# Fusion of image tokens, attention and a routed expert layer: the x of the first two superblocks gathered on PE, and expert loads unrolled

## The chip, the cores and the metric

The kernel runs on 1 core of one Trainium2 chip. The metric is the device time of one execution in microseconds, as the median of the runs. The trace comes from one profiled execution, whose own time stands in the table below.

## The reference

Two images of 64x64 with 3 channels are cut into patches of 1, 2 and 4 pixels, put in Hilbert order, embedded at three levels, and joined with 32 text tokens: 2 x 288 = 576 tokens of width 192. A layer norm, linear attention and an MLP follow. Then comes a routed expert layer, which is where the change lies:

```python
scores = jax.nn.softmax(xt @ gate_w.T, axis=-1)        # 576 x 32
topk_w, topk_idx = jax.lax.top_k(scores, 2)
topk_w = topk_w / (topk_w.sum(-1, keepdims=True) + 1e-20)
h = gelu(jnp.einsum('nd,edh->enh', xt, W1) + b1[:, None, :])   # 192 -> 512
h = gelu(jnp.einsum('enh,ehg->eng', h, W2) + b2[:, None, :])   # 512 -> 512
z = jnp.einsum('eng,egb->enb', h, W3) + b3[:, None, :]         # 512 -> 64
out_all = jnp.einsum('enb,ebo->eno', z, Wl) + bl[:, None, :]   # 64 -> 192
```

Each token's two experts are picked from `out_all`, weighted and added. All arithmetic is in float32; the 32 experts' weights are about 1.6 MB each.

## The kernel before, in words

One program has five instruction streams, SP, POOL, DVE, ACT and PE, which meet at semaphores. Up to about 133 us it computes tokens, attention, MLP, layer norm and routing (DVE lines 681 to 780). From there on the expert layer runs.

**Superblocks.** The 1152 token-expert pairs are sorted by expert into groups of 32 rows, one expert a group (a lane); four lanes make a superblock of 128 rows, called a block below. In this run there are 14. The rows lie in a DRAM buffer `rows` (`expert_rows`), zeroed at the start. DVE works out each pair's row number (`dest`, line 745) and, after that, the schedule: lane to number of loads (`number_of`), lane to place in the ring (`slot_of`), load to expert, place and freeing block (`load_of`), count of blocks (`total`), and the table of owners for the biases (`owner_T`, line 780). POOL scatters the normed tokens into `rows` with 12 indirect DMAs, six chunks of 96 tokens with two experts each (line 448).

**Weights.** SP loads experts into a ring of 9 places in SBUF (`ring`). Six experts are loaded early, with constant addresses (line 320, `load_expert` with six DMAs on lines 274 to 281). After the schedule, `load_next` reads expert, place and freeing block from `load_of` into registers (line 310), waits until the W2, W3 and Wl copies of that block are done (line 316), and issues the six DMAs. Loads run in a loop over pairs (line 332); between two of them SP waits for the landing of the load before and raises `s_kl` (`tell_loaded`, line 307). In this run there are 30 loads, 24 of them after the schedule. The engines copy each block's weights out of the ring into a working area: ACT copies W1 (line 975) and part of W2, DVE the rest of W2 (line 798) and W3 (line 811), POOL Wl (line 461). Each waits for `s_kl` first, and reads its places from `slot_of`.

**x of a block.** SP loads `bx` of block 1 from `rows` when all 12 scatters have landed (lines 328, 329). PE turns it with two transposes into PSUM bank 4 (`turn_block`, line 1294), ACT copies it to `bxT` (`copy_x`, line 957) and issues the load of the next block's `bx` (line 952).

**A block on PE.** `to_next_block` (line 1389) does W1 of the block after (line 1308), turns h2 of this one (line 1316), turns the x of the one after that, turns h1, then W3, the biases, W2 (line 1334) and Wl (line 1369). ACT applies gelu; its loop `fetch_w1` copies W1 two blocks ahead, also for blocks past the last. DVE's loop copies the turned h2, h1 and z, and W2 one block further ahead, also once past the last. `bh1` and `bh2`, the outputs of the two gelus, share the room of `norm`, which the scatter reads. `keep_warm` (line 1067) issues matmuls on the identity whose results nobody reads. POOL stores each block's output to `rows` (line 468); at the end it gathers the two rows of each token (line 501), DVE weights and adds them, and SP stores the output (line 340).

The order of PE ahead of the first block:

```python
pe.wait_ge(s_eb, 1)
pe.wait_ge(s_own_c, 1)
nb = blocks(pe)
keep_warm(32, 7)
turn_block(1)
keep_warm(3, 7)
w1_block(1)
turn_block(2)
```

## Time and profile before

| | us |
|---|---|
| median of 3 runs (lowest to highest) | 354.75 (352.35 to 357.11) |
| the profiled execution's own time | 353.34 |
| its span, first to last instruction | 351.7 |
| busy on PE, DVE, ACT, POOL | 246.2, 189.1, 151.0, 118.1 |
| granted clock of PE, mean share | 0.862 |
| moved by DMA | 59.08 MB |

All stretches below count from the start of the span; the profiled execution's own time is 1.6 us longer than its span. The engines overlap, so their busy times don't add up. A line of a timeline gives start, duration, engine, line, operation, the tiles it writes and reads, and in brackets how long the engine sat idle before it and what released it. SPq, ACTq and POOLq are the engines' own sequencers, which also issue DMAs.

### The profile page before, as it was taken

The numbers are of one execution on the slowest core, as the hardware profiler recorded it, in microseconds if no ns is written. First come the engines' busy times: TensorE is split into PE (matmuls) and PEld (weight loads), VectorE is DVE, ScalarE is ACT, GpSimd is POOL, SyncE is SP. The second block draws the span as 40 slices with busy tenths as digits, with TensorE's granted clock in tenths as the row PEclk, the third lists the DMA queues.
The fourth block names the chain that finished last, engine by engine and source line by source line (L and its number), as shares of the span: only waits on it lengthen the run. The fifth ranks groups of instructions, "written<-read, shape, count | busy, mean of one in ns | idle before, by whom it ended". The sixth has DMA issues, their size and how long they took to land.

```text
span 351.7 us, 7691 instructions
## 1 busy us (share of the span) xinstructions
PE 246.2 (70%) x2144; PEld 148.6 (42%) x2144; DVE 189.1 (54%) x532; ACT 151.0 (43%) x266; POOL 118.1 (34%) x219
## 2 busy tenths in 40 slices
PE   1999987988999612916999999998290297996000
PEld 1766764577789511902333333333040043332000
DVE  5898157558214686500686777774430455776031
ACT  3569201411440001704697777881710749873000
POOL 8993062005911106700033333333101003333471
PEclk9999998999999955766899999999587579998555
DMA  2436069995000001777879877897887888400031
GB/s 25 65 87 163 2 196 323 327 328 161 0 2 3 0 0 43 233 248 231 275 240 267 293 242 226 264 307 226 251 299 234 259 286 255 164 22 11 28 87 48
DMA packets 31748, 59.08 MB, mean 168 GB/s; under 512 B 9666, under 2 KB 20952, under 8 KB 27892
## 3 DMA queue, kind: packets, MB, share of 16 engines
q1 hardware_dynamic: 26372, 51.59, 47.0%
q0 software_dynamic: 3200, 5.83, 6.2%
q10 hardware_dynamic: 2160, 1.48, 1.5%
q8 instruction: 7, 0.11, 0.1%
q14 instruction: 9, 0.07, 0.1%
HBM read 54.21 MB, written 4.67 MB: 167 GB/s over the span
## 4 chain that ended last, share of the span: by engine, by line
PE 31%; issue 18%; SPq 17%; DVE 10%; POOL 9%; DMA 7%; ACT 4%; ACTq 2%; POOLq 1%; DVEq 0%
PE bank L1334 7%; SPq L310 4%; PE bank L1254 3%; DMA bx<-expert_rows 3%; PE bank L1262 3%; SPq L276 3%; DVE arena L550 3%; POOL arena L501 3%; DVE arena L546 3%; PE bank L1308 3%; POOL expert_rows L448 2%; SPq L281 2%; SPq L280 2%; PE bank L1194 2%; PE bank L1186 2%
## 5 line engine op out<-in xcount | busy, mean ns | idle before, releaser
L975 ACT COPY arena<-arena 97x1024 f32 x60 | 59.9, 1055 | 33.6 <-SPq L307 31.7
L798 DVE COPY arena<-arena 128x1024 f32 x90 | 59.3, 727 | 23.1 <-SPq L307 17.1
L1334 PE MATMUL bank<-arena,an_room 128*32 128x512 f32 x448 | 54.8, 607 | 0.5 <-DVE an_room L784 0.5
L461 POOL COPY arena<-arena 65x192 f32 x56 | 30.1, 577 | 71.1 <-PE bank L1369 71.1
L1308 PE MATMUL bank<-arena,bxT 96*32 96x512 f32 (+1 forms) x224 | 31.5, 686 | 23.6 <-ACT arena L975 23.6
L784 DVE COPY an_room<-bank 128x256 f32<-128x256 f32 x56 | 21.1, 419 | 35.7 <-PE bank L1316 35.6
L1067 PE MATMUL bank<-ident 128*128 128x128 f32 x210 | 29.3, 299 | 3.7 <-issue 3.7
L1067 PEld LDWEIGHTS bank<-ident 128*128 128x128 f32 x210 | 27.8, 212 | 5.0 <-issue 4.7
L1094 PE MATMUL bank<-arena 128*128 128x192 f32 x84 | 20.2, 372 | 4.6 <-ACT arena L891 2.4
L1308 PEld LDWEIGHTS bank<-arena,bxT 96*32 96x32 f32 (+1 forms) x224 | 7.6, 120 | 36.5 <-issue 35.9
L1334 PEld LDWEIGHTS bank<-arena,an_room 128*32 128x32 f32 x448 | 12.8, 110 | 22.9 <-issue 21.1
L468 POOL DMA_DIRECT2D expert_rows<-by x14 | 7.7, 547 | 43.7 <-ACT by L996 43.7
L404 POOL TENSOR_SCALAR var_e<-mv 96x3 f32<-96x3 f32 x6 | 1.6, 260 | 59.3 <-DVE mv L657 27.7
L1316 PE MATMUL bank<-ident,norm_room 128*128 128x128 f32 x112 | 20.1, 303 | 0.3 <-ACT norm_room L971 0.3
L1316 PEld LDWEIGHTS bank<-ident,norm_room 128*128 128x128 f32 x112 | 12.8, 150 | 15.0 <-issue 13.2
L448 POOL DMA_INDIRECT expert_rows<-norm_room,dest x12 | 11.5, 956 | 21.6 <-DVEq L746 18.2
L823 DVE COPY bzT<-bank 64x128 f32<-64x128 f32 x14 | 4.0, 283 | 27.2 <-PE bank L1359 27.2
L1094 PEld LDWEIGHTS bank<-arena 128*128 128x128 f32 x84 | 14.8, 209 | 8.7 <-ACT arena L891 3.0
L983 ACT COPY arena<-arena 128x1024 f32 x15 | 15.7, 1046 | 4.7 <-PE bank L1334 4.7
L988 ACT COPY arena<-arena 128x1024 f32 x14 | 14.6, 1046 | 0.0
L971 ACT ACTIVATE norm_room<-bank 128x256 f32<-128x256 f32 x28 | 9.2, 379 | 10.7 <-PE bank L1334 10.7
L1294 PE MATMUL bank<-ident,bx 128*96 128x128 f32 x30 | 6.5, 301 | 10.2 <-DMA bx<-expert_rows 10.2
(270 smaller groups left out, 427.3 us busy)
## 6 DMA issues: line engine op xcount, KB each, us to landing
arena<-in_L_ffn_W_dram SPq DMA_DIRECT2D x30, 1024.0 KB
arena<-in_L_ffn_W_dram SPq DMA_DIRECT2D x30, 384.0 KB
arena<-in_L_ffn_W_dram SPq DMA_DIRECT2D x30, 128.0 KB
expert_rows<-arena SPq DMA_DIRECT2D x1, 1920.0 KB, 8.4
arena<-in_L_ffn_Wl_dram SPq DMA_DIRECT2D x30, 48.0 KB
bx<-expert_rows ACTq DMA_DIRECT2D x15, 96.0 KB, 3.1
expert_rows<-by POOLq DMA_DIRECT2D x14, 96.0 KB, 3.4
arena<-in_L_attn_fc_w_dram POOLq DMA_DIRECT2D x2, 576.0 KB, 5.4
```

Source lines behind the costliest of these rows:

```text
L448: pool.indirect_dma_start(out=rows[:, :], out_offset=bass.IndirectOffsetOnAxis(ap=dest[:, c, k:k + 1], axis=0), in_=norm[:, c, :], in_offs ...
L461: ins = pool.tensor_copy(work_wl[:, j, :], ring[0:BOT + 1, bass.ds(found[j], 1), WL_AT:WL_AT + D].rearrange("p o f -> p (o f)"))
L784: dve.tensor_copy(dst[:, 2 * g:2 * g + 2, :], src[:, g * 2 * SLOTS:(g + 1) * 2 * SLOTS].rearrange("p (k s) -> p k s", k=2)).then_inc(done[ ...
L798: return dve.tensor_copy(work_w2[:, j, 2 * g:2 * g + 2, :].rearrange("p k f -> p (k f)"), ring[:, bass.ds(found[j], 1), W2_AT + g * 1024:W ...
L975: return act.copy(work_w1[:, j, :, :].rearrange("p k f -> p (k f)"), ring[0:DH + 1, bass.ds(found[j], 1), W1_AT:W1_AT + 2 * EHID].rearrang ...
L983: act.copy(work_w2[:, j, 0:2, :].rearrange("p k f -> p (k f)"), ring[:, bass.ds(found[j], 1), W2_AT:W2_AT + 1024].rearrange("p o f -> p (o ...
L988: act.copy(work_w2[:, j, 2:4, :].rearrange("p k f -> p (k f)"), ring[:, bass.ds(found, 1), W2_AT + 1024:W2_AT + 2048].rearrange("p o f -> ...
L1067: pe.matmul(bank[free][:, 0:128], ident[:, :], ident[:, :], start=True, stop=True)
L1094: ins = pe.matmul(bank[6 + i % 2][:, kk * D:(kk + 1) * D], hot[:, g % 2, (k + kk) * 128:(k + kk + 1) * 128], rows, start=True, stop=True)
L1308: ins = pe.matmul(bank[0][lane(j), :], bxT[0:r, k, lane(j)], work_w1[0:r, j, k, :], start=(k == 0), stop=(k == 1))
L1316: ins = pe.transpose(to[:, k * SLOTS:(k + 1) * SLOTS], hidden[:, k, :], ident[:, :])
L1334: ins = pe.matmul(bank[1][lane(j), :], bh1T[:, k, lane(j)], work_w2[:, j, k, :], start=False, stop=(k == 3))
```

## The change

The x of blocks 1 and 2 no longer goes through `rows`. DVE builds one-hot rows `hot_slot` (token by slot, for the 256 slots of both blocks) from `dest_f`, and PE multiplies the normed tokens with them: 12 matmuls a block, into bank 4 for block 1 and bank 7 for block 2. The scatter still runs, for the blocks from 3 on; its last four DMAs stand behind the spreading of the owners. SP loads `bx` of block 3 first, inside its series of loads. `hot_slot` lies where the working copies of W3 and Wl come later, so those wait for the gathers. `bh1` gets a buffer of its own, and ACT waits for the scatter ahead of gelu 2 of block 1, which overwrites `norm`. SP's loads after the schedule are 26 straight pieces (32 loads in all) with a constant place, two loads' registers read at once, and one wait in place of three; for that, POOL waits for the W2 and W3 copies ahead of its Wl copy. The loops of DVE and ACT end a block or two sooner, and the rest is written out without copies for blocks past the last. The gelu table is loaded right behind the softmax's exponent. The early places of loads (`load_no`) are no longer computed.

```diff
@@ sync
-            def load_next(k, pair):
+            def next_pair(k):
                 _, found = nc.values_load_multi_w_load_instructions(
-                    load_of[0:1, bass.ds(pair * 2 + k, 1), :].rearrange("p o t -> p (o t)"), [mybir.EngineType.SP], min_val=0, max_val=E - 1)
-                e, s, spent = found
-                s = nc.s_assert_within(s, 0, WBUF - 1, skip_runtime_bounds_check_because="a load's number modulo the length of the ring")
-                for copied in (s_w2e, s_w3c, s_wlc):
-                    sp.wait_ge(copied, spent)
-                    sp.nop(nofuse=True)
-                load_expert(sp, e, s, s_ld[k])
+                    load_of[0:1, k:k + 2, :].rearrange("p o t -> p (o t)"), [mybir.EngineType.SP], min_val=0, max_val=E - 1)
+                return found[0:2], found[2:4]
...
-            load_next(0, EARLY // 2)
-            load_next(1, EARLY // 2)
-            sp.wait_ge(s_sc, 16 * 2 * NC)
-            sp.dma_start(bx[:, :], rows[SLOTS:2 * SLOTS, :]).then_inc(s_xl, 16)
-            tell_loaded(0, EARLY // 2 + 1)
-            pairs = sp.value_load(total[0:1, 1:2], min_val=EARLY // 2 + 2, max_val=E // 2)
-            with sp.Fori(EARLY // 2 + 1, pairs) as pair:
-                load_next(0, pair)
-                tell_loaded(1, pair)
-                load_next(1, pair)
-                tell_loaded(0, sp.snap(pair + 1))
-            tell_loaded(1, pairs)
+            pair = next_pair(EARLY)
+            for k in range(EARLY, E):
+                expert, spent = pair[k % 2]
+                sp.wait_ge(s_wlc, spent)
+                sp.nop(nofuse=True)
+                load_expert(sp, expert, k % WBUF, s_ld[k % 2])
+                if k == EARLY + 2:
+                    sp.wait_ge(s_sc, 16 * 2 * NC)
+                    sp.dma_start(bx[:, :], rows[3 * SLOTS:4 * SLOTS, :]).then_inc(s_xl, 16)
+                if k % 2 == 1 and k + 1 < E:
+                    pair = next_pair(k + 1)
+                if k > EARLY:
+                    tell_loaded(k - 1)
+            tell_loaded(E - 1)
@@ gpsimd, fetch_wl and ahead of the loop
+                pool.wait_ge(s_w2e, b1 + 1)
+                pool.nop(nofuse=True)
+                pool.wait_ge(s_w3c, b1 + 1)
+                pool.nop(nofuse=True)
                 pool.wait_ge(s_wl, b1)
...
+            pool.wait_ge(s_dest, 1)
+            pool.wait_ge(s_zd, 16)
+            scatter_tokens(range(NC - 2))
             pool.wait_ge(s_sched, 1)
             pool.wait_ge(s_own_c, 1)
+            spread_owners(1, 0)
+            scatter_tokens(range(NC - 2, NC))
             nb = blocks(pool)
-            spread_owners(1, 0)
+            pool.wait_ge(s_xt, 2)
             fetch_wl(1, 0)
@@ vector, behind the owner table
+            dve.wait_ge(s_row, 1)
+            for c in range(NC):
+                last = dve.tensor_scalar(hot_slot[:, c, :], slot_row[:, :], dest_f[:, c, 0:1], None, ALU.is_equal)
+            link(last)
+            for c in range(NC):
+                dve.scalar_tensor_tensor(out=hot_slot[:, c, :], in0=slot_row[:, :], scalar=dest_f[:, c, 1:2], in1=hot_slot[:, c, :],
+                                         op0=ALU.is_equal, op1=ALU.add).then_inc(s_hs, 1)
...
+            dve.wait_ge(s_xt, 2)
             fetch_w3(found)
...
-            with dve.Fori(0, nb - 1) as b:
+            with dve.Fori(0, nb - 2) as b:
...
+            copy_h2(most)
+            copy_h1(nb)
+            copy_z(most)
+            fetch_w3(found)
+            copy_zT(most)
             copy_h2(nb)
@@ scalar
-            copy_x(1)
+            copy_x(1, bank[4])
...
-            copy_x(2)
+            copy_x(2, bank[7])
...
+            act.wait_ge(s_sc, 16 * 2 * NC)
             gelu_2(1)
@@ tensor
+            def gather_block(i, to):
+                for k in range(2):
+                    for c in range(NC):
+                        if i == 0 and k == 0:
+                            pe.wait_ge(s_hs, c + 1)
+                        ins = pe.matmul(to[0:DH, k * SLOTS:(k + 1) * SLOTS], norm[:, c, k * DH:(k + 1) * DH],
+                                        hot_slot[:, c, i * SLOTS:(i + 1) * SLOTS], start=(c == 0), stop=(c == NC - 1))
+                ins.then_inc(s_xt, 1)
...
             pe.wait_ge(s_eb, 1)
+            keep_warm(12, 3)
             pe.wait_ge(s_own_c, 1)
+            gather_block(0, bank[4])
+            gather_block(1, bank[7])
+            pe.wait_ge(s_sched, 1)
             nb = blocks(pe)
-            keep_warm(32, 7)
-            turn_block(1)
-            keep_warm(3, 7)
+            keep_warm(6, 3)
             w1_block(1)
-            turn_block(2)
```

## Rows read from the trace of the kernel before

**Rows 1.** The page, the chain that ended last: share of the span by engine.

```profile
PE 31%; issue 18%; SPq 17%; DVE 10%; POOL 9%; DMA 7%; ACT 4%; ACTq 2%; POOLq 1%; DVEq 0%
```

**Rows 2.** The timeline of POOL (start us, us, engine, line, op, tiles, count, idle before).

```profile
141.17 0.92 POOL L448 DMA_INDIRECT expert_rows<-norm_room,dest  x1 [0.30 <-issue]
142.40 0.97 POOL L448 DMA_INDIRECT expert_rows<-norm_room,dest  x1 [0.30 <-issue]
...
148.68 1.20 POOL L461 COPY arena<-arena 65x192 f32 x4
...
208.85 2.40 POOL L461 COPY arena<-arena 65x192 f32 x4 [5.11 <-PE bank L1369]
```

**Rows 3.** The chain of waits, 147 to 166 us (start us, us, what).

```profile
147.51 4.91 DMA expert_rows<-norm_room,dest
...
152.47 5.14 DMA bx<-expert_rows
...
158.48 6.68 DMA bx<-expert_rows
```

**Rows 4.** The timeline of PE, 159 to 175 us.

```profile
159.58 3.30 PE L1308 MATMUL bank<-arena,bxT 96*32 96x512 f32 x16
...
171.90 1.90 PE L1308 MATMUL bank<-arena,bxT 96*32 96x512 f32 x16
...
174.23 0.38 PE L1294 MATMUL bank<-ident,bx 128*96 128x128 f32 x2
```

**Rows 5.** Waits, 205 to 292 us: us in total, times, longest us.

```profile
ACT arena L975 <- SPq L307: 31.7, 4, 16.9
```

**Rows 6.** The timeline of ACT, near 287 us.

```profile
287.51 1.04 ACT L975 COPY arena<-arena 97x1024 f32 x1 [3.91 <-SPq L307]
```

**Rows 7.** The timeline of SP: DMAs of early loads, of the 17th and the 29th.

```profile
64.66 0.36 SPq L274 DMA_DIRECT2D arena<-in_L_ffn_W_dram  x1
...
67.21 0.44 SPq L281 DMA_DIRECT2D arena<-in_L_ffn_bl_dram  x1
...
74.74 0.36 SPq L274 DMA_DIRECT2D arena<-in_L_ffn_W_dram  x1
...
211.50 0.35 SPq L274 DMA_DIRECT2D arena<-in_L_ffn_W_dram  x1
...
214.95 0.57 SPq L281 DMA_DIRECT2D arena<-in_L_ffn_bl_dram  x1
...
289.80 0.35 SPq L274 DMA_DIRECT2D arena<-in_L_ffn_W_dram  x1
```

**Rows 8.** Line 310 on SP, 211 to 292 us: ns min/median/max, first and last start.

```profile
L310 SPq TENSOR_LOAD <-load_of x12: 834/838/1057, 215.8 to 287.8; - x12
```

**Rows 9.** The timeline of all engines, 318 to 321 us.

```profile
318.23 4.00 DVE L798 COPY arena<-arena 128x1024 f32 x6
...
320.39 0.68 PE L1316 MATMUL bank<-ident,norm_room 128*128 128x128 f32 x4 [0.33 <-ACT norm_room L971]
```

**Rows 10.** The timeline of DVE, near 139 us.

```profile
138.63 0.25 DVE L780 CAST owner_T<-bank 96x96 bf16<-96x96 f32 x1 [0.15 <-DVE slot_of L532]
```

**Rows 11.** Groups by line and shape on DVE: busy us, mean ns of one.

```profile
L858 DVE SCALAR_TENSOR_TENSOR norm_room<-arena,tw,h 96x192 f32<-96x192 f32 x6 | 2.5, 414 | 17.0 <-DMA arena<-expert_rows,dest 17.0
...
L605 DVE TENSOR_SCALAR arena<-arena 96x288 f32<-96x288 f32 x4 | 1.2, 306 | 1.3 <-ACT arena L926 1.3
```

**Rows 12.** Line 1067 by stretch: busy us (count), granted clock, DMA share, GB/s.

```profile
140.00:142.00 2.00, 2.00 (x9) 2.00 (x10) 0.50 0.27 78
...
146.00:148.00 2.00, 2.00 (x21) 2.00 (x20) 1.00 0.95 322
```

**Rows 13.** The timeline of ACT, near 140 us.

```profile
139.58 1.28 ACT L1001 ACT_TABLE_LOAD   x1 [18.18 <-issue]
```

**Rows 14.** All engines by stretch, with granted clock, DMA share and GB/s.

```profile
52.00:80.00 28.00, 24.41 (x138) 17.05 (x137) 17.02 (x57) 6.09 (x20) 2.81 (x8) 0.94 1.04 324
...
211.50:290.00 78.50, 52.77 (x582) 21.42 (x580) 37.46 (x92) 39.80 (x64) 15.13 (x32) 0.83 0.83 263
```

More of the change, by code:

```diff
@@ L441, in _, with scatter_tokens @@
                 rstd(r1, mv[:, :, 1], 1e-5, b).then_inc(s_r, 1)
-            pool.wait_ge(s_dest, 1)
-            pool.wait_ge(s_zd, 16)
-            for c in range(NC):
-                for k in range(2):
-                    pool.indirect_dma_start(out=rows[:, :], out_offset=bass.IndirectOffsetOnAxis(ap=dest[:, c, k:k + 1], axis=0),
-                                            in_=norm[:, c, :], in_offset=None).then_inc(s_sc, 16)
+            pool.iota(slot_row[:, :], [[1, 2 * SLOTS]], base=SLOTS, channel_multiplier=0,
+                      allow_small_or_imprecise_dtypes=True).then_inc(s_row, 1)
+            def scatter_tokens(chunks):
+                for c in chunks:
+                    for k in range(2):
+                        pool.indirect_dma_start(out=rows[:, :], out_offset=bass.IndirectOffsetOnAxis(ap=dest[:, c, k:k + 1], axis=0),
+                                                in_=norm[:, c, :], in_offset=None).then_inc(s_sc, 16)
             def spread_owners(b1, at):
@@ L850, in _ @@
                 fetch_w2(found[LANES:], after, 1, s_w2b)
+            found = slots(mybir.EngineType.DVE, dve.snap(most * LANES), LANES)
+            copy_h2(most)
[3 more added lines that the diff above has]
+            copy_zT(most)
             copy_h2(nb)
@@ L1025, in fetch_w1 @@
                 gelu_1(act.snap(b1 + 1))
-                if last is not None:
-                    copy_y(last)
+                copy_y(y_of)
                 await_weights(act, number)
                 copy_w1(found[1:], 0)
-                copy_x(act.snap(b1 + 2))
+                copy_x_and_load(act.snap(b1 + 2))
                 for j in range(1, LANES):
@@ L1047, in _ @@
             copy_w2_last(found, 2)
-            with act.Fori(1, most) as last:
-                b1 = act.snap(last + 1)
-                at = act.snap(last * LANES + 2 * LANES)
-                fetch_w1(b1, at, last)
+            with act.Fori(1, last_but_two) as before_b1:
+                fetch_w1(act.snap(before_b1 + 1), act.snap(before_b1 * LANES + 2 * LANES), before_b1)
+            found = slots(mybir.EngineType.Activation, act.snap(most * LANES + LANES - 1), 1)
+            gelu_2(most)
+            fetch_w2_second(found[0])
+            gelu_1(nb)
+            copy_y(last_but_two)
             gelu_2(nb)
@@ L1054, in _ @@
             copy_y(nb)
-            act.wait_ge(s_xl, nb * 16 + 32)
+            act.wait_ge(s_xl, most * 16)
             act.nop(nofuse=True)
@@ L1286, in _, with turn_block @@
             pe.transpose(bank[7][0:3 * E, 0:TC], owner[:, :, :].rearrange("p r e -> p (r e)"), ident[0:TC, 0:TC]).then_inc(s_own_T, 1)
-            pe.wait_ge(s_sched, 1)
-            def turn_block(b1):
-                pe.wait_ge(s_xl, b1 * 16)
+            def gather_block(i, to):
+                for k in range(2):
+                    for c in range(NC):
[4 more added lines that the diff above has]
+                ins.then_inc(s_xt, 1)
+            def turn_block(loads):
+                pe.wait_ge(s_xl, loads * 16)
                 pe.nop(nofuse=True)
@@ L1387, in _, with to_next_block @@
             w2_half(1, 1)
-            def to_next_block(b1, after, later):
+            def to_next_block(b1, after):
                 w1_block(after)
                 turn_hidden(b1, bh2, s_h2, bank[3], s_t2)
-                turn_block(later)
+                turn_block(b1)
                 turn_hidden(after, bh1, s_h1, bank[2], s_t1)
```

64 lines of the change are left out of this document (32 added, 32 removed).

## The prediction

> **What bounds the kernel now.** Read the split of the span first, then who waited for whom, then the chain of waits stretch by stretch. No engine is busy throughout: the chain that ended last lies 31% on PE, 17% on SP's sequencer, 7% on DMA [rows 1]. It has three parts that the diff touches.
>
> *The start of the experts.* Twelve indirect DMAs scatter the tokens, one every 1.23 to 1.28 us; the seventh starts at 141.17, the eighth at 142.40 [rows 2], so the first near 133.6, when the row numbers are known. From the twelfth, 4.91 us pass until they have landed, 5.14 until bx of superblock 1 is loaded, and after its x is copied 6.68 more until superblock 2's is [rows 3]. So block 1's W1 matmuls start at 159.58 and block 2's at 171.90 [rows 4]. The first six experts' weights have lain in the ring all the while.
>
> *The middle.* A block costs 9.31 us when nothing is missing. Between 205 and 292 us ACT waited 31.7 us in 4 waits for SP to say that weights are loaded [rows 5]; the last ended at 287.51 [rows 6]. SP issues a load, tells the one before, and goes on. The 17th load begins at 211.50, the 29th at 289.80: (289.80-211.50)/12 = 6.53 us each [rows 7]. Telling the 27th, right after the 28th's issue, is what let ACT go at 287.51. SP itself never waits for a landing there: it is occupied with issuing. The six DMAs take 4.02 us (211.50 to 214.95+0.57), and the other 2.5 us are register loads, waits and the loop; reading the register triple alone takes 0.84 [rows 7, 8]. The 17th load could not begin sooner, because it overwrites the 8th load's place, which POOL's Wl copy of block 5 (208.85, 2.40 us long) gives free [rows 2, 7].
>
> *The tail.* DVE copies W2 for a block that does not exist from 318.23 for 4.0 us, while PE's last transposes, done from 320.39 on, wait to be copied [rows 9].
>
> **The change part by part.**
>
> *Start.* DVE's owner table is copied at 138.63+0.25 [rows 10]. The schedule loses two or three tiny operations (-0.2, neglected). Then six TENSOR_SCALARs and six SCALAR_TENSOR_TENSORs of 96x256 build the one-hots. Nearest rows: 0.306 us for 96x288 and 0.414 for 96x192 [rows 11]; scaled, 0.29 and 0.48, so 6 x 0.77 = 4.6 us, ending at 143.5, the first chunk ready at 141.2. Behind them on DVE wait the W2 copies of block 1, 4.6 us later than before (ending near 150.4) and needed about 154: hidden, with 3 to 4 us of cover.
>
> PE adds 24 matmuls of 128 columns. The same size in the old warm-up ran at 9 records in 2 us under a granted clock of 0.50 and 21 records in 2 us at 1.00, two records a matmul: 0.44 or 0.19 us [rows 12]. Those two levels are 1.2 and 2.4 GHz; the old warm-up began at 140.0, was at 0.50 until 144 and at 1.00 from 146. Now twelve warm-up matmuls (5.3 us at the low level) begin at 136.4, when PE has turned the owners, and the gather follows at once, so I take the high level from about 142. The first six follow DVE to 144.0; 18 more at 0.2 end at 147.6; reading the block count takes PE about 1.1 us, six warm-ups 1.2: W1 of block 1 starts at 150.0. At the low level throughout it is 155.5. ACT is not later: its table load (1.28 us at 139.58) moves to an idle place [rows 13], so its six weight copies end near 146 and x is copied by 147.
>
> From W1 of block 1 to W1 of block 2 took 12.3 us [rows 4]. Of these, 2.1 to 2.4 were the wait for bx of block 2, which is gone, and the W1 and first W2 matmuls ran at the low clock (3.30 instead of 1.90, and 1 us in W2). What is late next is ACT: gelu, four W1 copies, copy of x, some 7.4 us after 151.9's matmuls began at 150.0. So block 2 starts between 157.5 and 159.5, against 171.90: I take 13 us earlier.
>
> bx of block 3 now comes from SP after the scatter. Scatter chunks 5 and 6 come after the owners are spread, 0.9 us later; the last lands near 153, bx 5.1 later at 158.2, behind the ninth expert. PE wants it 2.3 us into block 2's step (174.23-171.90), near 161 [rows 4]: hidden by about 3 us. DVE's W3 and POOL's Wl copies wait for both gathers (147.6) and are needed after 155. ACT's gelu 2 waits for the scatter, 153, and comes at 159. All hidden.
>
> *Stream.* Loads are unrolled with a constant place, one freeing wait instead of three, two loads' registers read at once and no loop branch. SP's cost per load: with all addresses constant the six DMAs took 2.99 us (64.66 to 67.21+0.44), with both ends computed 4.02 [rows 7]; one computed end I put halfway, 3.5. Of the other 2.5, half the register reads, one wait and the tell remain, 1.3: 4.8 us, bounds 3.1 and 6.5. Then DMA sets the pace. In the early stretch two loads were in flight and a load came every 5.04 us (64.66 to 74.74 is two) at a DMA share of 1.04; between 211.5 and 290 the share was 0.83 [rows 7, 14]. Squeezing 6.53 by 0.83/1.04 gives 5.2; with block traffic closer together, 5.3. Lower end 5.0, upper 6.5.
>
> The 17th load still starts when block 5 is copied, so it shifts with the start. From there the 27th was told 287.5-211.5 = 76.0 us later. New: ten spacings of 5.3 plus 8 to 10 us for a load to land (10.1 with two in flight, [rows 7]): 62. Gain 14. The wait does not go away; block 11 still waits some 12 us for its weights. POOL's new waits on W2 and W3 copies precede its wait for PE's Wl matmuls, which themselves need both: nothing. Two more loads (32 instead of 30) end about 15 us before the output stores: nothing.
>
> *Tail.* Without the W2 copies, DVE copies h2 at 320.8 instead of 322.2: 1.4 us. ACT's surplus W1 copies lay beside PE: nothing.
>
> Sum against the profiled execution, 353.34 us (span 351.7 and 1.6 around it): 353.3 - 13 - 14 - 1.4 = 325. The median of the runs shown, 354.75, is 1.4 above it; I predict 326.
>
> **Where a page speaks otherwise.** SBUF — State Buffer, "Who interferes with whom", of the Trainium skill says that a VectorE operation in a mode that uses both ports shuts GpSimd out for its whole length, descriptor writing too; that would be the late scatter below. The scatter DMA beside DVE's W2 copies took 0.97 us, the one before it, with DVE idle, 0.92 [rows 2]: the trace agrees at most for POOL's own copies. DMA: Bandwidth & Descriptors, "Bandwidth", of the skill puts the limit from HBM at about 358 GB/s for one core; a load of 1.6 MB would then take an estimated 4.6 us and SP would set the pace, as in the first rival. The early stretch shows 324 GB/s, lower.
>
> **The rivals.**
> - *SP sets the pace at 4.8.* Ten spacings save 5 us more: 320. For: 5.04 with constants is itself a wait for landings. Against: share 1.04 at 324 GB/s [rows 14] looks full.
> - *The clock stays low.* If the gather, fed by DVE, doesn't count as steady work, block 2 starts at 164, not 159: 331. For: the clock was 0.50 for the first 4 us of the warm-up [rows 12].
> - *The scatter is late.* Twelve DVE operations block POOL's descriptors for 4.6 us; bx of block 3 comes at 163 instead of 161: 328. For: POOL's Wl copies took 1.20 with DVE idle, 2.40 beside its W2 copies [rows 2]. Against: 0.97 for a scatter DMA beside them.
> - *The stream keeps 6.5.* If the register work stays or the landings limit, only start and tail are won: 339. With a low clock too, 345: within 2%.
> - *Slower.* SP's straight program of 26 loads must be fetched over the DMA engines that the weights fill. Ten spacings decide: above 6.53+14.4/10 = 8.0 us a load it is slower than before, above 8.7 by over 2% (at 9, 363). For: nothing fetched the loop's body anew. Against: the six straight loads at the start issued without a gap at share 1.04 [rows 7, 14].
>
> **How the numbers follow.** Forecast 0.57, SP's pace 0.12, low clock 0.09, late scatter 0.05, stream unchanged 0.09, both 0.04, slower 0.04. The range runs from 317 (5.0 a load and the clock high) to 339 (stream unchanged), leaving out about 0.12. Faster by over 2% (below 347.7), which is about what a measurement of this kernel can tell from no change: 0.92; same 0.04; slower 0.04.
>
> **What would show it.** W1 of block 1 near 150 and of block 2 near 159, granted clock 1.0 there, PE's two waits for bx ahead of them gone. Loads after the 17th 5.3 us apart, with SP now waiting for landings, and a share near 1.0. ACT still waiting for weights before block 11, about 12 us, and hardly before block 10. h2 copied right after the last transposes. Wrong would be: spacing above 6, gaps between SP's DMA issues, W1 of block 1 after 156, or bx of block 3 holding up PE.

## The result and the profile after

The changed kernel takes 344.0 us (median of 4 executions, 339.77 to 344.38) against 354.94 for the kernel before (4 executions, 352.35 to 357.11): a ratio of 0.967, 95% interval 0.957 to 0.977. It is faster, by 11 us where 29 were forecast, and slower than the whole range of 317 to 339. The profiled execution took 343.85 us with a span of 342.2, against 351.7 before.

Later, beside the last experiments, the same kernel was measured again: 337.0 us (median of 6, 332.32 to 346.4), ratio 0.939 [0.932, 0.947]. The intervals leave out executions more than 1.5% above the fastest of their kernel, so they are narrower than this spread. Over all ten the median is 339.7 us, just above the range; the second median lies inside it. The kernel before stayed between 352.0 and 359.1 in all its runs.

**The start came as forecast, and was half lost again one block later.** The first view is PE's timeline of the changed kernel (start, length, operation, in brackets the idle time before it and what ended it); it answers to [rows 4]. The second is block 3's W1 in the kernel before.

```profile
148.78 1.93 PE L1339 MATMUL bank<-arena,bxT 96*32 96x512 f32 x16
...
156.67 1.91 PE L1339 MATMUL bank<-arena,bxT 96*32 96x512 f32 x16
158.51 0.66 PE L1347 MATMUL bank<-ident,norm_room 128*128 128x128 f32 x4
164.37 0.63 PE L1325 MATMUL bank<-ident,bx 128*96 128x128 f32 x2 [5.21 <-DMA bx<-expert_rows]
...
172.82 1.47 PE L1339 MATMUL bank<-arena,bxT 96*32 96x512 f32 x12
```
```profile
180.27 1.91 PE L1308 MATMUL bank<-arena,bxT 96*32 96x512 f32 x16
```

W1 (L1339) of block 1 starts at 148.78 and of block 2 at 156.67, 15.2 us before the 171.90 of before; the granted clock is 1.00 from 140 to 158 us. Then PE stands still for 5.21 us until bx of block 3 is there, and block 3 starts at 172.82, only 7.5 us earlier than its 180.27 in the trace of before. SP's sequencer and the chain of waits show why (start, length; L277 is a load's first DMA, L332 the load of bx):

```profile
140.92 0.38 SPq L277 DMA_DIRECT2D arena<-in_L_ffn_W_dram  x1
...
144.78 0.35 SPq L277 DMA_DIRECT2D arena<-in_L_ffn_W_dram  x1
...
151.80 0.36 SPq L277 DMA_DIRECT2D arena<-in_L_ffn_W_dram  x1
...
156.06 0.35 SPq L332 DMA_DIRECT2D bx<-expert_rows  x1
...
204.29 0.36 SPq L277 DMA_DIRECT2D arena<-in_L_ffn_W_dram  x1
...
208.15 0.64 SPq L277 DMA_DIRECT2D arena<-in_L_ffn_W_dram  x1
...
273.08 0.34 SPq L277 DMA_DIRECT2D arena<-in_L_ffn_W_dram  x1
```

```profile
148.85 7.19 DMA expert_rows<-norm_room,dest
156.06 8.18 DMA bx<-expert_rows
```

The third computed load (a load after the schedule) goes out at 151.80, when the first has landed. SP then waits for the scatter. The scatter's last DMA, issued at 148.85, has landed only at 156.06, 7.19 us later; it took 4.91 before [rows 3]. At once bx goes out, and its 96 KB need 8.18 us beside two loads of weights; it took 5.14 before [rows 3]. So the two transfers became slower by 2.3 and 3.0 us.

**The stream of loads hardly quickened.** SP became cheap: from the 17th load to the 18th, which waits for no landing, 208.15 - 204.29 = 3.9 us. But from the 18th to the 28th the loads come 6.5 us apart ((273.08 - 208.15)/10 = 6.49; 6.53 before, [rows 7]), since SP now waits for them to land: between 205 and 292 us 13 times, for 19.6 us in all. So ACT waits for weights almost as long as before (31.3 us in 4 waits; 31.7 in 4, [rows 5]). In the same stretch, SP's waits for landings and ACT's for weights (total, times, longest), and the end of ACT's last one, which answers to [rows 6]:

```profile
SPq L310 <- DMA arena<-in_L_ffn_bl_dram: 19.6, 13, 2.9
```
```profile
ACT arena L1000 <- SPq L310: 31.3, 4, 16.7
```
```profile
278.99 1.04 ACT L1000 COPY arena<-arena 97x1024 f32 x1 [2.88 <-SPq L310]
```

The windows of the changed kernel (busy time of each engine, then granted clock, DMA share, GB/s) stand beside [rows 14]:

```profile
52.00:80.00 28.00, 24.41 (x139) 17.25 (x138) 16.68 (x55) 6.08 (x20) 3.07 (x9) 0.94 1.04 325
211.50:290.00 78.50, 52.03 (x572) 21.35 (x564) 37.05 (x91) 42.10 (x69) 16.51 (x35) 0.85 0.97 272
258.00:266.00 8.00, 0.00 (x0) 0.00 (x0) 0.00 (x0) 0.00 (x0) 0.46 (x2) 0.76 0.96 271
```

The DMA share rose from 0.83 to 0.97 and the rate only from 263 to 272 GB/s: the engines are busier with almost the same bytes. In the third window PE, DVE and ACT do nothing at all and the rate is still 271, so their work is not what slows the DMA there.

In the second measurement the profiled execution (339.68 us) had the same start, with its 17th load at 204.30, but a quicker stream:

```profile
211.50:290.00 78.50, 58.14 (x618) 23.91 (x610) 42.30 (x100) 46.37 (x77) 20.35 (x39) 0.85 1.03 292
```
```profile
273.21 1.04 ACT L1000 COPY arena<-arena 97x1024 f32 x1 [3.38 <-SPq L310]
```

It moved 292 GB/s in place of 272, and ACT's last wait ended 273.21 - 204.30 = 68.9 us after the 17th load. The same kernel thus needs 74.7 us for this stretch in one execution and 68.9 in another, against 76.0 before and 62 forecast.

**The tail** gave what it should. DVE copies h2 right after PE's transposes, where [rows 9] had 4 us of W2 copies first:

```profile
312.60 0.69 PE L1347 MATMUL bank<-ident,norm_room 128*128 128x128 f32 x4 [0.33 <-ACT norm_room L996]
...
313.40 0.76 DVE L797 COPY an_room<-bank 128x256 f32<-128x256 f32 x2 [2.94 <-PE bank L1347]
```

In one sum, for the first profiled execution against the one of before: -7.2 us up to the 17th load (211.50 to 204.29), -1.3 from there to ACT's last wait (76.0 to 74.7), +0.7 in the last blocks (a new wait for bx, below), -1.7 in the tail: -9.5, as the spans have it.

### The profile page after: what moved, and what is told of

Read it like the earlier page. It is cut to its first block, busy times and chain, and to the rows that moved or that the text cites. A ratio compares the mean times of both kernels' runs of the same rounds, so it can differ in the third digit from the quotient of the medians.

```text
span 342.2 us, 7593 instructions
## 1 busy us (share of the span) xinstructions
PE 245.1 (72%) x2154; PEld 148.2 (43%) x2154; DVE 187.6 (55%) x530; ACT 146.0 (43%) x260; POOL 117.8 (34%) x219
## 4 chain that ended last, share of the span: by engine, by line
PE 34%; DMA 25%; DVE 15%; issue 8%; POOL 6%; SPq 5%; ACT 3%; ACTq 1%; POOLq 1%; DVEq 0%
DMA arena<-in_L_ffn_bl_dram 16%; PE bank L1365 6%; DMA bx<-expert_rows 5%; PE bank L1279 3%; PE bank L1287 3%; DVE arena L558 3%; POOL arena L510 3%; DVE arena L554 3%; PE bank L1219 2%; PE bank L1092 2%; DMA expert_rows<-norm_room,dest 2%; PE bank L1317 2%; PE bank L1211 2%; PE bank L1339 2%; PE bank L1119 2%
## 5 line engine op out<-in xcount | busy, mean ns | idle before, releaser
L1000 ACT COPY arena<-arena 97x1024 f32 x56 | 55.8, 1052 | 49.4 <-SPq L310 31.7
L811 DVE COPY arena<-arena 128x1024 f32 x84 | 55.3, 727 | 19.9 <-SPq L310 16.9
L465 POOL COPY arena<-arena 65x192 f32 x56 | 28.9, 556 | 79.7 <-PE bank L1400 73.7
L1339 PE MATMUL bank<-arena,bxT 96*32 96x512 f32 (+1 forms) x224 | 30.2, 660 | 22.7 <-ACT arena L1000 22.7
L1092 PE MATMUL bank<-ident 128*128 128x128 f32 x176 | 23.7, 289 | 0.0
L1092 PEld LDWEIGHTS bank<-ident 128*128 128x128 f32 x176 | 22.3, 204 | 1.0 <-issue 0.7
L1339 PEld LDWEIGHTS bank<-arena,bxT 96*32 96x32 f32 (+1 forms) x224 | 7.4, 117 | 34.8 <-issue 34.1
L1008 ACT COPY arena<-arena 128x1024 f32 x14 | 14.6, 1045 | 4.2 <-PE bank L1365 4.1
L1013 ACT COPY arena<-arena 128x1024 f32 x14 | 14.6, 1045 | 0.0
L989 ACT ACTIVATE bh<-bank 128x256 f32<-128x256 f32 x28 | 9.2, 381 | 10.2 <-PE bank L1339 10.0
L824 DVE COPY arena<-arena 128x256 f32 x56 | 13.3, 299 | 0.0
L510 POOL DMA_INDIRECT arena<-expert_rows,dest x12 | 11.1, 928 | 5.6 <-issue 3.4
```

Source lines behind the costliest of these rows:

```text
L465: ins = pool.tensor_copy(work_wl[:, j, :], ring[0:BOT + 1, bass.ds(found[j], 1), WL_AT:WL_AT + D].rearrange("p o f -> p (o f)"))
L510: pool.indirect_dma_start(out=picked_y[c][:, k, :], out_offset=None, in_=rows[:, :], in_offset=bass.IndirectOffsetOnAxis(ap=dest[:, c, k:k ...
L811: return dve.tensor_copy(work_w2[:, j, 2 * g:2 * g + 2, :].rearrange("p k f -> p (k f)"), ring[:, bass.ds(found[j], 1), W2_AT + g * 1024:W ...
L824: ins = dve.tensor_copy(work_w3[:, j, :, :].rearrange("p k f -> p (k f)"), ring[:, bass.ds(found[j], 1), W3_AT:W3_AT + 4 * BOT].rearrange( ...
L1000: return act.copy(work_w1[:, j, :, :].rearrange("p k f -> p (k f)"), ring[0:DH + 1, bass.ds(found[j], 1), W1_AT:W1_AT + 2 * EHID].rearrang ...
L1008: act.copy(work_w2[:, j, 0:2, :].rearrange("p k f -> p (k f)"), ring[:, bass.ds(found[j], 1), W2_AT:W2_AT + 1024].rearrange("p o f -> p (o ...
```

## The experiments

Line numbers in the diffs are left out, and "..." stands for lines that are not shown; "after" is the changed kernel in its first profile.

**Is it the addresses, the source, or the stretch?** One run takes constant sources everywhere, and for the first loads other experts than for the later ones.

```diff
-                load_expert(sp, k, k, s_ld[k % 2])
+                load_expert(sp, 26 + k, k, s_ld[k % 2])
...
-                load_expert(sp, expert, k % WBUF, s_ld[k % 2])
+                load_expert(sp, k % EARLY, k % WBUF, s_ld[k % 2])
```

> The first six loads take the constant experts 26 to 31 and every later load the constant expert k modulo 6, so the later blocks multiply by other experts' weights; the waits, the sizes and the number of loads are those of the changed kernel. Read: the spacing of the first loads (6 of them, from about 52 to 80 us) and of the loads from the 17th on, and what the DMA engines moved there. Theory E, addresses from a register make the later loads slow: both stretches at about 5.0 us a load and 325 GB/s, so the last 13 loads take some 15 us less. Theory B, where an expert's weights lie in the DRAM sets the rate: the first six at 6.4 us, the later ones at 5.0. Theory P, it is the stretch of the kernel and not the source (other traffic on the engines, or the pacing of the two loads in flight): the first six at 5.0 us, the later ones at 6.4 as they are, 264 to 277 GB/s.

```profile
52.00:80.00 28.00, 24.40 (x125) 16.52 (x124) 15.67 (x50) 5.78 (x19) 2.60 (x7) 0.88 1.04 328
211.50:290.00 78.50, 55.06 (x593) 22.74 (x595) 38.54 (x95) 43.43 (x70) 15.52 (x34) 0.83 0.99 278
```

Early 328 GB/s, late 278, the loads from the 18th on 6.25 us apart ((294.9 - 207.4)/14). So theory P holds: addresses from registers and the place of the experts in DRAM are not the cause. What is left is the stretch, or what has gone before it.

**Is it the stage of the blocks?** Eight more loads ahead of the first six make 14 in a row, before any block runs.

```diff
+            for k in range(8):
+                load_expert(sp, k % EARLY, k % EARLY, s_ld[k % 2])
+                if k:
+                    sp.wait_ge(s_ld[(k - 1) % 2], ((k - 1) // 2 + 1) * 16 * LOAD_DMAS)
             for k in range(EARLY):
...
```

> Ahead of its six first loads SP makes eight more of the same six experts into the same six slots, paced alike, so that 14 loads run without a pause from 47 us on, in the stage where the six ran at 4.8 to 5.1 us each; only W of experts 0 to 5 is read, and the later stream is left as it is. Theory A, a stream of loads slows the longer it runs without the queue being emptied: from about the 8th load the spacing is 5.8 us or more and an 8192-byte packet takes 400 ns or more, though no block runs yet. Theory P, it is the stage of the blocks that slows it (copies, the traffic of bx and by): all 14 loads at 4.8 to 5.2 us, 345 to 380 ns a packet.

SP's first DMA of some of the 14 loads, the windows, and two stretches of 1.5 us of the DMA's own view, the first at the second load's W2 (61.5 to 63 us), the second later in the same stream (107.5 to 109):

```profile
65.11 0.34 SPq L277 DMA_DIRECT2D arena<-in_L_ffn_W_dram  x1
...
70.18 0.34 SPq L277 DMA_DIRECT2D arena<-in_L_ffn_W_dram  x1
...
86.78 0.34 SPq L277 DMA_DIRECT2D arena<-in_L_ffn_W_dram  x1
...
117.16 0.34 SPq L277 DMA_DIRECT2D arena<-in_L_ffn_W_dram  x1
...
123.50 0.34 SPq L277 DMA_DIRECT2D arena<-in_L_ffn_W_dram  x1
```
```profile
52.00:80.00 28.00, 24.39 (x140) 18.00 (x140) 16.41 (x55) 6.09 (x20) 3.10 (x9) 0.94 1.03 321
85.00:125.00 40.00, 33.61 (x216) 30.37 (x216) 17.63 (x62) 10.21 (x17) 15.22 (x24) 0.98 1.03 279
```
```profile
DMA packets 76, 0.62 MB, mean 415 GB/s; under 512 B 0, under 2 KB 0, under 8 KB 0
...
DMA packets 162, 0.33 MB, mean 219 GB/s; under 512 B 21, under 2 KB 61, under 8 KB 148
```

The spacing grows from 5.07 us (fourth to fifth load) to 6.12 on the average of the 8th to the 14th ((123.50 - 86.78)/6; the last is 6.34), at the same share of 1.03, with no block and nothing of by or bx about. The rate, 279 GB/s, is that of the late stretch, reached in the early one: theory A. What the prediction took for the DMA's pace is the first loads of a stream. The last fence shows what changes: at 61.5 us all 76 packets are W2's 8192 bytes, and each took 314 ns. At 107.5 us, long packets and the shorter ones of other DMAs run side by side, and the 14 long ones that start there took 526 ns on the average; over whole loads the mean goes from 342 ns in the second load to 420 to 447 in the 8th to 13th. The packet records do not name the engine, but such a mix means that the 16 DMA engines are no longer at the same place in a load.

That can be followed in every trace: the time from the first to the last 8192-byte packet of one load's W2 is a measure of how far the engines have drifted apart. Worked out from the packet records of 13 of the runs, the changed kernel and experiments with two loads in flight (pauses over 7.2 us left out):

```
first to last W2 packet   loads   8192-byte packet   to the next load   moved
under 3.5 us (mean 2.97)    59        346 ns             4.81 us       337 GB/s
3.5 to 4.5 us               66        374 ns             5.37 us       315 GB/s
4.5 to 5.5 us              117        391 ns             5.70 us       299 GB/s
over 5.5 us (mean 6.05)    155        421 ns             6.19 us       282 GB/s
```

Two things weaken this table as an argument. Of the first row's 59 loads, 57 are early ones, the first loads of their stream. And the packets were sorted to loads by their order in time, so the measure can't exceed the time to the next load, which the last row all but reaches (6.05 of 6.19). A measure without that ceiling is when a load lands: each engine reports its share of a DMA by an event, 69 events a load here. In after the last 33 events of a load came within 1.0 us on the average in the first four loads, and within 4.3 us from the 17th on. Over these 13 runs, the third of the loads with the least of this spread (mean 1.7 us) landed 5.2 us apart, the middle third (3.0) 5.9 and the last third (4.3) 6.2. Often few engines make up most of it: from the 17th load on, the last three events of a load came on the average 1.8 us behind the one before them (0.1 us in the first four loads), and SP tells a load only when all of its events are there.

**More or fewer loads in flight.** With one, SP waits for each load before the next; with three, it tells load k - 2 where it told k - 1 (and has a third semaphore).

```diff
-                if k > EARLY:
-                    tell_loaded(k - 1)
...
+                tell_loaded(k)
```

> In the computed stream SP waits for each load itself before it issues the next one, so one load is in flight instead of two and the queue empties between them. Theory A, a queue that is emptied after each load stays fast: an 8192-byte packet takes 345 to 365 ns all through, and the spacing stays near the 6.45 us of the changed kernel although each load now pays for its own issue and landing; the kernel within 6 us of the changed one. Theory P, the packets stay at 415 to 455 ns, the spacing goes to 8 us, and the last 13 loads take 20 us more.

```diff
-                if k > EARLY:
-                    tell_loaded(k - 1)
+                if k > EARLY + 1:
+                    tell_loaded(k - 2)
...
```

> SP tells and waits for the landing of load k - 2 behind the issue of load k, where it was k - 1, with a third landing semaphore; the computed stream has up to three loads in flight. Theory W, the DMA engines run dry between a landing and the issue of the load after the next (share 0.95 to 0.97 late, 1.04 early): the spacing falls from 6.45 towards 5.0 to 5.5 us and the kernel gains 8 to 15 us. Theory M, the engines are busy and each packet takes longer (431 ns against 351): the spacing stays at 6.2 to 6.5 us, a packet takes longer still, and what is told one load later costs up to 5 us.

The late windows, one load in flight and then three:

```profile
211.50:290.00 78.50, 44.20 (x420) 18.12 (x412) 26.79 (x64) 30.02 (x48) 11.20 (x28) 0.72 0.60 197
```
```profile
211.50:290.00 78.50, 54.06 (x566) 21.89 (x570) 36.13 (x90) 42.07 (x68) 15.86 (x32) 0.83 1.04 272
```

One: 391.2 us, loads 8.5 us apart, 8192-byte packets 357 to 410 ns. A miss for both theories: emptying the queue gave only part of the packets' speed back, and a lone load costs over 8 us, so two are needed. In this run the scatter's last DMA, issued at 148.79 as one load ended (the next went out at 149.91), had landed by 151.04, 2.25 us later; in after it took 7.19. Three: 345.0 us (344.28 to 348.72), share 1.04 and again 272 GB/s; from the 23rd load to the 30th they come 6.1 to 6.7 us apart. The engines were not starved (theory M).

**Shorter packets?** W1 in 96 packets of 4096 bytes instead of 192 of 2048, alone and under the 14 early loads:

```diff
-            sp.dma_start(into(0, DH, W1_AT, 2 * EHID).rearrange("p o (k f) -> p (o k) f", k=2),
-                         at("L0_ffn_W1").rearrange("o (k p) h -> p (o k) h", p=DH)).then_inc(loaded, 16)
+            sp.dma_start(into(0, DH, W1_AT, 2 * EHID), at("L0_ffn_W1").rearrange("o (p k) h -> p o (k h)", k=2)).then_inc(loaded, 16)
...
-                    ins = pe.transpose(bank[4][0:DH, k * SLOTS:(k + 1) * SLOTS], bx[:, k * DH:(k + 1) * DH], ident[:, :])
+                    ins = pe.transpose(bank[4][0:DH, k * SLOTS:(k + 1) * SLOTS], bx[:, k:D:2], ident[:, :])
```

> W1 is fetched as rows 2p and 2p+1 for partition p, so 96 packets of 4096 bytes in place of 192 of 2048, and x is turned by the same rule (every second column); nothing else is changed. Theory V, the short packets of W1 are what a drifting stream loses by: in the sixth of the early loads they take 140 ns each, 2.0 us a load, and beside them an 8192-byte packet of another DMA engine takes 500 to 600 ns instead of 314. Then the early spacing falls from 4.8-5.1 to 4.2-4.6 us, the late one from about 6.4 to 5.2-5.7, and the kernel gains 8 to 14 us on the changed one (330 to 336). Theory M, the bytes set the rate however they are cut: 4.8 to 5.1 and 6.2 to 6.5 us as before, 340 to 344 us.

> The 14 uninterrupted early loads again, with W1 in rows of 4096 bytes. Theory V: from the 8th load on 4.5 to 5.2 us a load instead of 5.7 to 6.3, an 8192-byte packet under 370 ns. Theory M: 5.7 to 6.3 us again, 400 to 445 ns.

The first gives 330.6 us (328.41 to 341.29), ratio 0.930 [0.925, 0.934], which looks like theory V. The late window of its profile and the early one of the second run:

```profile
204.00:240.00 36.00, 32.47 (x369) 13.21 (x369) 25.01 (x57) 27.53 (x45) 12.52 (x22) 1.00 1.01 334
```
```profile
85.00:125.00 40.00, 34.67 (x226) 31.24 (x224) 17.66 (x59) 10.21 (x17) 15.69 (x25) 0.99 0.98 282
```

334 GB/s late: the full early rate, in this execution. But its early loads kept 4.7 to 5.2 us, and the 14 loads fell to 282 GB/s as with short packets (279): theory V is refuted where the stream can be seen alone. In the profiled execution W2's packets spread over only 3.7 to 4.7 us up to 257 us, and there the loads came every 5.2 us; then the spread grew to 6 and the spacing to 6.2. From the issue of its 17th load to the landing of its 27th it took 61.8 us, just the forecast's 62. Another of the four executions took 341.3, and with the same rows in a further kernel (below) all four took 336.7 to 340.6, so this looks like luck; but it was not run again, and that the rows had no part in it is not shown. The advice of the Trainium skill (Perfetto Trace Analysis, "DMA Optimizations") that going from 2 KB to 4 or 8 KB can improve throughput dramatically gets no support from the 14 loads (279 against 282 GB/s).

**Is the drift the cause, or does it only go along?** The next load is issued only when W1 of the load before has landed on all engines, or W1, b1 and W2; and the first of these under the 14 early loads.

```diff
+            def first_landed(k):
+                sp.wait_ge(s_fd[k % 2], (k // 2 + 1) * 16 * FIRST_DMAS)
...
                 if k > EARLY:
                     tell_loaded(k - 1)
+                first_landed(k)
```

> SP issues load k + 1 when load k - 1 and W1 of load k have landed (W1 has a semaphore of its own), in the early and in the computed loads; W2, W3 and Wl of load k, 3 us of transfer, are then still to come. Theory G, the DMA engines drift apart by as much as the loads in flight allow, and packets of different loads and sizes side by side are slow: W2's 8192-byte packets of one load spread over at most 4.5 us instead of 6, the late spacing is 5.2 to 5.7 us instead of 6.4, and the kernel takes 326 to 336 us. Theory C, the spread only goes with a slow memory: the spacing stays at 6.2 or more, and the kernel takes 342 to 352 us, since SP issues later.

> As the run before, but load k + 1 is issued only when W1, b1 and W2 of load k have landed, so only W3 and Wl (0.18 MB, about half a microsecond) are left to cover its issue and the first packets' way. Theory G: the spread falls to 2.8 to 3.5 us and 8192-byte packets take 310 to 350 ns, while some 1.5 us a load are lost in gaps: spacing 6.0 to 6.8 us. Theory C: packets stay above 400 ns and the spacing goes to 7.5 us or more.

> The 14 uninterrupted early loads, with each issued when W1 of the one before has landed. Theory G: the spacing of the 8th to the 14th is 5.0 to 5.4 us instead of 5.7 to 6.3, the spread of W2's packets under 4.5 us. Theory C: 5.7 us or more.

The late windows, behind W1 and then behind W2:

```profile
204.00:240.00 36.00, 30.11 (x346) 11.95 (x346) 22.14 (x55) 21.51 (x35) 11.95 (x24) 1.00 0.95 284
240.00:270.00 30.00, 15.79 (x121) 6.20 (x122) 10.25 (x22) 14.61 (x24) 2.04 (x6) 0.63 0.98 298
270.00:290.00 20.00, 19.10 (x242) 8.77 (x240) 14.94 (x36) 16.30 (x28) 6.89 (x13) 0.96 0.98 303
```
```profile
240.00:270.00 30.00, 17.59 (x194) 7.38 (x186) 13.30 (x32) 12.59 (x21) 5.41 (x12) 0.78 0.65 213
```

Behind W1: 336.7 us (333.21 to 337.45). In the late loads the spread of W2's packets is 3.6 to 5.4 us, a packet takes 347 to 425 ns, and the rate is 284 to 303 GB/s where after had 264 to 274 in the same three windows, at about the same share; but a load still takes 5.97 us on the average, above G's 5.7, since gaps open. Against the changed kernel's second profile nothing is left of it: that had 298, 282 and 284 GB/s in these windows, and its loads came 5.9 us apart from the 18th to the 28th, as these do. Behind W2: 373.0 us; the spread is 3.4 to 5.1, but packets take 360 to 439 ns, not 310 to 350, and a load 7.6. In the early stretch the 8th to 14th loads came 5.7 us apart against 6.1, in one execution each: at C's bound. So the drift can be bounded by the issue, but that this quickens the stream is not shown. That drift and rate go together is shown; that the drift is the cause is not.

**bx of block 3.** It can go out one load earlier, or from ACT's own queue; or the wait can be taken away, by reading a block of zeros ahead of all computed loads, which leaves block 3's tokens out of its x. In the last two SP's own load of bx is gone.

```diff
-                if k == EARLY + 2:
+                if k == EARLY + 1:
                     sp.wait_ge(s_sc, 16 * 2 * NC)
```

> SP issues the load of bx for block 3 behind the second computed load instead of behind the third, waiting there for the scatter (about 153 us). Theory Q, the transfer is late because it stands behind a third load in the queue: bx lands at about 158 to 161, block 3's first W1 starts at 166 to 168 instead of 172.8, and 4 to 5 us of it reach the end because the 17th load waits for block 5. Theory S, the transfer is slow wherever it stands as long as two loads are in flight: the PE waits until 163 or later, less than 2 us gained.

```diff
             act.wait_ge(s_sc, 16 * 2 * NC)
+            load_block(3)
             gelu_2(1)
...
```

> ACT issues the load of bx for block 3 in its own queue, at its wait for the scatter (about 157 us), and SP issues its loads without it. Theory Q, SP's queue order makes it late: bx lands 3.5 to 7 us later, at 160.5 to 164, block 3's first W1 starts 1 to 4 us earlier than the 172.8 of the changed kernel, and 0 to 4 us reach the end. Theory S, the transfer is slow in whatever queue: 164 and no gain.

```diff
+            sp.dma_start(bx[:, :], rows[(MAXB + 2) * SLOTS:(MAXB + 3) * SLOTS, :]).then_inc(s_xl, 16)
             sp.wait_ge(s_sched, 1)
...
```

> The load of bx for block 3 reads a block of the row buffer that holds only zeros and is issued ahead of the computed loads, so it is in place long before; block 3's tokens are then left out of its x. Its first transposes no longer wait. Theory B, this wait is the step that ate the start's gain: block 3's first W1 at 164 to 166 us instead of 172.7, the blocks up to the ninth 7 us earlier, the 17th load at about 197 instead of 204.3, and 5 to 7 us reach the end: 336 to 339 us, or less where the stream is also quicker. Theory R, the weights of block 3 would come late anyhow: block 3 not before 169, less than 3 us at the end.

One load earlier, the DMA issues between 148 and 175 us (KB each, us to landing) and ACT's next wait for weights:

```profile
bx<-expert_rows ACTq DMA_DIRECT2D x2, 96.0 KB, 8.5
bx<-expert_rows SPq DMA_DIRECT2D x1, 96.0 KB, 1.8
```
```profile
204.48 1.04 ACT L1000 COPY arena<-arena 97x1024 f32 x1 [7.43 <-SPq L310]
```

From ACT's queue, the same view and PE's wait; then, with zeros, PE's transposes of bx and block 3's W1:

```profile
bx<-expert_rows ACTq DMA_DIRECT2D x3, 96.0 KB, 7.2
```
```profile
162.49 0.64 PE L1323 MATMUL bank<-ident,bx 128*96 128x128 f32 x2 [4.78 <-DMA bx<-expert_rows]
```
```profile
160.05 0.38 PE L1323 MATMUL bank<-ident,bx 128*96 128x128 f32 x2
...
166.09 1.90 PE L1337 MATMUL bank<-arena,bxT 96*32 96x512 f32 x16
```

One load earlier, bx lands in 1.8 us and block 3 starts at 165.10; but SP had stood waiting for the scatter with the queue empty, the third load went out at 156.99 instead of 151.80, and ACT then waited 7.43 us for weights: 342.6 us, no gain at the end. From ACT's queue bx is 7.2 us under way and PE waits 4.78 us. Block 3 starts at 170.82, in theory Q's range, but in this execution block 2 had started earlier too; the step between them is 15.6 us (155.22 to 170.82) against 16.15 in after, as theory S says. This run's 335.2 us come for the most part from its stream, 308 GB/s in 204 to 240 us. Another queue is no way past two loads. The Trainium skill (DMA: Bandwidth & Descriptors, "Queues, rings and completion order") says that each DMA engine takes turns between the queues with work for it; the 7.2 against 1.8 us agree with shared engines. Without the wait block 3 starts at 166.09, 6.7 us earlier, and the 17th load at 197.59 instead of 204.29: theory B, up to there. So the wait of 5.21 us cost 6.7 us at the 17th load. How much of that reaches the end the medians can't tell (336.8 us here; 344.0 and 337.0 for the changed kernel).

**Thirty loads** leaves out the two redundant ones.

```diff
-            for k in range(EARLY, E):
+            for k in range(EARLY, 30):
```

> The loop ends at the 30th load, so the two redundant loads at the end are gone; nothing else is changed. Theory 1, the two loads take the memory bandwidth from the last blocks' reads of bx: the 1.65 us wait of the PE for bx in the last block but one goes, the load of bx falls from 6.7 to about 3 us, and the kernel gains 1 to 2 us. Theory 2, the end is set by ACT and PE alone: within 0.5 us.

PE's wait for bx in the last block but one, 1.65 us in after, is 0.23 with thirty loads:

```profile
296.87 0.40 PE L1325 MATMUL bank<-ident,bx 128*96 128x128 f32 x2 [1.65 <-DMA bx<-expert_rows]
```
```profile
291.31 0.39 PE L1325 MATMUL bank<-ident,bx 128*96 128x128 f32 x2 [0.23 <-DMA bx<-expert_rows]
```

So the prediction's "two more loads: nothing" was off by some 0.8 us (this block takes 10.05 us against 9.2). The 336.2 us (329.72 to 340.96) again hold more of the stream's rate than of the edit.

**Together.** Thirty loads with ACT's bx, the same with long rows, and ACT's bx with long rows and the next load behind W1 (twice).

> Both of the earlier edits: the load of bx for block 3 from ACT at its wait for the scatter, and 30 loads. If their gains are separate (one at block 3, one in the last two blocks) the medians of 335.2 and 336.2 us go to 332 to 334 us; if both only show how the rate of the stream varies from run to run, about 336.

> The rows of 4096 bytes together with bx of block 3 from ACT and 30 loads. Theory V: 323 to 330 us. Theory M: 333 to 339 us, as the run without the rows.

> Rows of 4096 bytes for W1, bx of block 3 from ACT, and the next load issued when W1 of the one before has landed, with all 32 loads. Theory G with separate gains: late spacing 5.3 to 5.7 us and 324 to 331 us. If the three only draw different lots of the same spread of stream rates: 333 to 340 us.

> The changed kernel as it is. If its stream's rate is drawn by lot in each run: a spread of 10 us or more, from 332 to 345, with a median of 338 to 344. If its rate is fixed by the code: all runs within 340 to 345.

> The kept edits as they were (W1 in rows of 4096 bytes, bx of block 3 from ACT, the next load behind W1 of the one before). Theory G, the bounded drift takes the lot out: 332 to 338 us, no run above 339, at least 4 us under the median of the changed kernel beside it. Otherwise the two medians lie within 3 us of each other.

338.2, 337.1 and 334.5 us: gains that looked separate did not add up. Side by side, the changed kernel took 337.0 (332.32 to 346.4) and the kept edits 335.9 (332.98 to 337.72). Of ten executions each, the kept edits have a median of 335.4 with a spread of 4.7 us, the changed kernel 339.7 with 14.1. So the executions of the kept edits lie closer together, as theory G expected; but with bx from ACT alone (332.16 to 336.65) or the next load behind W1 alone (333.21 to 337.45) four executions lie as close, so which edit does it is not shown. The gain of at least 4 us beside the changed kernel was not there in that pair. The kept edits are 5% below the kernel before (0.946 [0.941, 0.952]), and not surely faster than the changed one.

## Why the prediction was wrong

The step that failed most is that of the stream: a load every 5.3 us, got by squeezing 6.53 us by the ratio of two DMA shares. The runs showed 6.5 us in the first profile and 5.9 in the second. The other is the wait for bx of block 3, put at nothing; it cost 6.7 us at the 17th load. Both came with a sign that the prediction had named: a spacing above 6, and bx of block 3 holding up PE.

- **Start, right.** 150.0 and 157.5 to 159.5 were forecast for blocks 1 and 2; it was 148.78 and 156.67, at the high clock. "The clock stays low" did not happen.
- **"bx of block 3 ... hidden by about 3 us", wrong.** The step had the scatter landed near 153 and bx 5.1 us later, both taken from before. It saw bx "behind the ninth expert", but put the two loads of weights beside it at nothing. The scatter landed at 156.06, 3 us late, and bx took 8.18 us, 3 us more, so it was there at 164.24 instead of 158.2. POOL issued the last scatter DMA at 148.85, hardly later than the 147.51 + 0.9 that were taken, so the rival "the scatter is late" did not happen as it was told; its result, a late bx, came by way of the transfers. So 13 us of start became 7.2 at the 17th load; taking the wait out gave 6.7 us there.
- **"Squeezing 6.53 by 0.83/1.04", wrong, and the largest miss.** 14 us were forecast; 1.3 came in the first profile and 7.1 in the second (76.0 - 68.9). SP's cost did fall, to 3.9 us, below the 4.8 taken, and DMA did set the pace. But a share below 1 is not room of that size: 0.97 moved 272 GB/s where 0.83 had moved 263. And the early stretch was no measure of the pace: it ends with the sixth load, and with 14 loads in a row the spacing went from 5.07 to 6.12 us there too. The page cited there (DMA: Bandwidth & Descriptors, "Bandwidth", of the Trainium skill, 358 GB/s) was above the trace already; no lasting stretch here went over 334.
- **Tail, right** (1.4 forecast, 1.7 measured), less 0.7 for the redundant loads.
- The sum, for the first profile: 5.8 us missing at the start, 12.7 in the stream and 0.7 at the end, less the 0.3 that the tail gave beyond its forecast, make 18.9, from 325 to 343.85. The rival "the stream keeps 6.5" (339, given 0.09) was the case in that execution, with bx's wait on top; in the second the stream lay between the rival and the forecast. The rival with SP at 4.8 fell with the landings. The slower one did not occur: SP's six issues of a load followed each other without gaps.
- Two slips of its arithmetic bear on nothing here: 345 us are 2.7% below 354.75 and not within 2%, and 1.63 MB at 358 GB/s take 4.5 us, not 4.6.

## What to carry to other kernels

Read the pace of a DMA stream from a stretch as long as the one to be predicted, and watch its spacing from load to load: the first loads ran at 325 GB/s, the same stream mostly at 264 to 308 once it had lasted ten. A free share of the DMA engines is not time to be won until the packets' own durations are shown to hold when it is filled. A small transfer that is needed soon cost 1.8 us in an empty queue here and 7 to 8 beside two large loads, whichever queue issued it; when a change moves such a transfer behind a stream, count that. And run the changed kernel more than four times before its gain is put to an edit: two medians of this one lie 7 us apart.

## What was not expected of the hardware

- The DMA engines drift apart within one stream, and the rate goes with it: 337 GB/s when a load's W2 packets lie within 3.5 us, 282 when they spread over 6. An 8192-byte packet took 314 ns among its like and 526 beside shorter ones of other DMAs. A load waits for its last engines: three of its 69 landing events came 1.8 us behind the others on the average in the late loads of after. Why mixed packets are so slow, what starts the drift, and whether it is the cause of the rate is open.
- How far it goes differs between executions of one kernel: the late stream moved 268 GB/s between 204 and 240 us in the changed kernel's first profile and 298 in its second, and its times reach from 332.3 to 346.4 us. The kernel before, paced by SP's issue, stayed within 352.0 to 359.1, about 2%.
- The scatter's last DMA took 7.19 us beside two loads of weights in after, and 2.25 with one load in flight, as that load ended.
